# Row numbers of the fetches read straight from the sorted edge list, and the fetch loops written out

### Which function is being tuned?

```python
# layer 0, twice: GAT with 4 heads
e = leaky_relu(a_s[src] + a_d[dst], 0.2)
ex = exp(e - segment_max(e, dst)[dst])
out = segment_sum(h[src] * (ex / segment_sum(ex, dst)[dst])[:, :, None], dst)
# layer 1: plain sum of projected neighbours
out = relu(x @ W1.T + segment_sum((x @ W2.T)[src], dst))
# layer 2: attention with edge features, 1 head
a = leaky_relu(sum((h[src] + edge_attr @ We.T + be) * attn, -1), 0.01)   # then as in layer 0
# layer 3: typed attention with 32 heads, two rounds, rows by (src, edge type)
```

### What does the change do?

In the passes of layers 0, 1 and 2 the copy into `ix`, its ring and its semaphore's use go away. The fetches' address operand is the column of `e_src` itself, and the GpSimd program is written out for the whole pass, with the wait for a free place in the ring kept. Layer 3 (kind "hgt") keeps its copies and its loop; the other engines' programs are unchanged.

```diff
--- before.py
+++ after.py
@@ -629,7 +629,7 @@
     QT = 1 if kind == "ee" else CT // 4
     LT = BF16 if kind == "gat" else F32
     with Phase(core, name) as ph:
-        ix = ph.sb("ix", [128, 2 * NB, CT], I32)
+        ix = ph.sb("ix", [128, 2 * NB, CT], I32) if kind == "hgt" else None
         g = ph.sb("g", [128, NB, CT, max(F + WO, W)])
         here = ph.sb("here", [128, 2, CT, P + 1])
         stage = ph.sb("stage", [P + 1, 2, CT, WO])
@@ -676,7 +676,15 @@
                 for j in range(CT):
                     gp.indirect_dma_start(g[:, b % NB, j, 0:W], None, table,
                                           bass.IndirectOffsetOnAxis(ap=ix[:, b, j:j + 1].bitcast(U32), axis=0)).then_inc(s_g[b % NB], 16)
-            piped(gp, NCH, [(0, indices), (1, gather)], 2 * NB)
+            if kind == "hgt":
+                piped(gp, NCH, [(0, indices), (1, gather)], 2 * NB)
+            else:
+                for k in range(NCH):
+                    if k >= NB:
+                        gp.wait_ge(s_out, CT * (k - NB + 1))
+                    for j in range(CT):
+                        gp.indirect_dma_start(g[:, k % NB, j, 0:W], None, table,
+                                              bass.IndirectOffsetOnAxis(ap=idx[:, k * CT + j:k * CT + j + 1].bitcast(U32), axis=0)).then_inc(s_g[k % NB], 16)
 
         @block.sync
         def _(sp):
@@ -2391,7 +2399,6 @@
     xt, wkv, bkv, gain, qt, bq, w1, w2, b1, b2, mask = (o[n] for n in ("xt", "wkv", "bkv", "gain", "qt", "bq", "w1", "w2", "b1", "b2", "mask"))
     with Phase(core, "l1_edges") as pe_:
         RB = 8
-        ix = pe_.sb("ix", [128, 8, EG], I32)
         g = pe_.sb("g", [128, RB, EG, D])
         here = pe_.sb("here", [128, 4, EG, P])
         y = pe_.sb("y", [P, 4, 512])
@@ -2406,7 +2413,7 @@
         ht = pe_.sb("ht", [128, 2, 2, P])
         out = pe_.psum("out", [P, EG, 512])
         side = pe_.psum("side", [128, 4, 512])
-        s_ix, s_here, s_out, s_added = (pe_.sem(n) for n in ("ix_ready", "here", "out", "added"))
+        s_here, s_out, s_added = (pe_.sem(n) for n in ("here", "out", "added"))
         s_g = [pe_.sem(f"g_in{b}") for b in range(RB)]
         s_kv, s_y, s_sq, s_ve, s_sd, s_ln, s_gram, s_gm, s_a, s_av = (
             pe_.sem(n) for n in ("kv", "y", "sq", "ve", "sd", "ln", "gram", "gm", "a", "av"))
@@ -2420,18 +2427,12 @@
 
         @block.gpsimd
         def _(gp):
-            def indices(i, b):
-                if later(i, RB):
+            for i in range(NG):
+                if i >= RB:
                     gp.wait_ge(s_out, EG * (i - RB + 1))
-                gp.tensor_copy(ix[:, b, :], core.e_src[:, bass.ds(i * EG, EG)]).then_inc(s_ix, 1)
-
-            def gather(i, b):
-                gp.wait_ge(s_ix, i + 1)
-                gp.nop(nofuse=True)
                 for j in range(EG):
-                    gp.indirect_dma_start(g[:, b, j, :], None, table,
-                                          bass.IndirectOffsetOnAxis(ap=ix[:, b, j:j + 1].bitcast(U32), axis=0)).then_inc(s_g[b], 16)
-            piped(gp, NG, [(1, gather), (0, indices)], 8)
+                    gp.indirect_dma_start(g[:, i % RB, j, :], None, table,
+                                          bass.IndirectOffsetOnAxis(ap=core.e_src[:, i * EG + j:i * EG + j + 1].bitcast(U32), axis=0)).then_inc(s_g[i % RB], 16)
 
         @block.tensor
         def _(pe):
```

### What does the profiler show before the change?

One profiled execution on the slowest core, in us unless ns is written; L12 is line 12 of the kernel. 1 busy time (PEld: TensorE's weight loads), 2 busy tenths in 40 slices (PEclk: granted clock), 3 DMA queues, 4 the chain that ended last, 5 costly groups with the idle time before them and its releaser, 6 DMA issues. The chain is left out here.

```text
span 7949.6 us, 108271 instructions
## 1 busy us (share of the span) xinstructions
PE 5184.5 (65%) x21657; PEld 3647.6 (46%) x21658; DVE 4994.5 (63%) x12038; ACT 2383.1 (30%) x5922; POOL 3662.9 (46%) x3784
## 2 busy tenths in 40 slices
PE   4554277747765676675946665776777777776764
PEld 3554144434443654454923344663444444444443
DVE  6787477767776346644166565237999639996453
ACT  0000155325521220001213212223777227772321
POOL 1888277437730146772137720133666116662014
PEclk9999977777787898786956677899999899998787
DMA  1332444324430662334823421774667236772026
GB/s 68 125 126 94 66 125 128 79 67 126 125 61 19 220 214 82 88 90 125 303 62 107 107 45 31 245 229 159 208 209 211 59 108 212 211 211 81 23 92 201
DMA packets 567529, 1020.86 MB, mean 128 GB/s; under 512 B 188186, under 2 KB 328414, under 8 KB 558568
## 3 DMA queue, kind: packets, MB, share of 16 engines
q0 software_dynamic: 191616, 489.64, 22.9%
q1 hardware_dynamic: 345129, 495.90, 19.3%
q10 hardware_dynamic: 30528, 32.52, 1.2%
HBM read 926.84 MB, written 90.26 MB: 128 GB/s over the span
## 5 line engine op out<-in xcount | busy, mean ns | idle before, releaser
L677 POOL DMA_INDIRECT l_hgt_ep_g<-l_tkm,l_hgt_ep_ix x832 | 922.6, 1109 | 445.5 <-PE l_hgt_ep_out L762 241.7
L677 POOL DMA_INDIRECT l_gat_ep_g<-l_gat_th,l_gat_ep_ix x832 | 835.6, 1004 | 240.1 <-issue 230.3
L762 PE MATMUL l_gat_ep_out<-l_gat_ep_g,l_gat_ep_here 128*126 128x264 f32 x1664 | 702.4, 566 | 151.9 <-DVE l_gat_acc L911 142.9
L470 POOL DMA_INDIRECT recs<-place_stage,place_pos x400 | 520.5, 1301 | 143.6 <-issue 135.9
L762 PEld LDWEIGHTS l_gat_ep_out<-l_gat_ep_g,l_gat_ep_here 128*126 128x126 f32 x1664 | 386.9, 263 | 376.7 <-DVE l_gat_acc L911 300.2
L2261 DVE TENSOR_TENSOR f_moe_experts_yb<-f_moe_experts_py,f_moe_experts_b2s 128x256 f32<-128x256 f32 x208 | 88.4, 425 | 718.4 <-PE f_moe_experts_py L2244 703.0
L2212 POOL DMA_INDIRECT f_moe_experts_xg<-f_moe_tx,f_moe_tok x208 | 196.5, 945 | 738.5 <-PE f_moe_experts_px L2225 622.0
L762 PE MATMUL l_hgt_ep_out<-l_hgt_ep_g,l_hgt_ep_here 128*126 128x288 f32 x1664 | 500.5, 424 | 53.0 <-DVE l_hgt_ep_g L897 51.7
L2432 POOL DMA_INDIRECT l_edges_g<-l_table,l_edges_ix x416 | 417.4, 1003 | 180.2 <-issue 100.7
L2235 PE MATMUL f_moe_experts_phid<-f_moe_experts_xt,f_moe_experts_w1b 128*128 128x128 f32 x3392 | 430.7, 282 | 73.4 <-DMA f_moe_experts_b1b<-in_L_ffn_b 62.9
L801 ACT COPY l_gat_ep_stage<-l_gat_ep_out 30x264 f32<-30x264 f32 x832 | 308.0, 371 | 555.8 <-PE l_gat_ep_out L762 543.2
(11 more groups left out here) (592 smaller groups left out, 11696.2 us busy)
## 6 DMA issues: line engine op xcount, KB each, us to landing
l_hgt_ep_hot<-locrow SPq DMA_DIRECT2D x208, 256.0 KB, 4.8
f_moe_experts_w1b<-in_L_ffn_w SPq DMA_DIRECT2D x32, 1024.0 KB
f_moe_experts_w2b<-in_L_ffn_w SPq DMA_DIRECT2D x32, 1024.0 KB
f_moe_experts_w1b<-in_L_ffn_w SPq DMA_DIRECT2D x64, 512.0 KB
f_moe_experts_w2b<-in_L_ffn_w SPq DMA_DIRECT2D x64, 512.0 KB
f_moe_experts_w1b<-in_L_ffn_W SPq DMA_DIRECT2D x56, 512.0 KB
f_moe_experts_w2b<-in_L_ffn_W SPq DMA_DIRECT2D x56, 512.0 KB
l_gat_ep_hot<-locrow SPq DMA_DIRECT2D x104, 256.0 KB
```

Of the source, the lines that this page charges most:

```text
L470: gp.indirect_dma_start(recs, bass.IndirectOffsetOnAxis(ap=pos[:, b, j:j + 1].bitcast(U32), axis=0), stage[:, b, j, :], None).then_inc(sca ...
L677: gp.indirect_dma_start(g[:, b % NB, j, 0:W], None, table, bass.IndirectOffsetOnAxis(ap=ix[:, b, j:j + 1].bitcast(U32), axis=0)).then_inc( ...
L762: pe.matmul(out[:, t % 4, 0:WO], here[:, b % 2, t, :], g[:, b, t, F:F + WO], start=True, stop=True).then_inc(s_out, 1)
```

### How fast was the old version?

| | |
|---|---|
| time, median of 3 | 7957.1 us |
| span of the profiled execution | 7949.6 us |
| PE / DVE / ACT / POOL busy | 5184.5 / 4994.5 / 2383.1 / 3662.9 us |
| two GAT passes, first to last start of a fetch | 946.4 to 2276.1 us, with other work between them |
| layer 1 pass, the same | 3004.1 to 3626.3 us |
| layer 2 pass, the same | 4120.8 to 4646.6 us |

### Did it help?

The edit saved 1.3% of the run time.

The changed kernel takes 7849.99 us, the median of 4 runs (7848.4 to 7871.73), against 7954.35 us before, the median with a fourth run added: the ratio is 0.9868, with a 95% interval of [0.9853, 0.9883], about 104 us less. The profiled executions differ by 7949.6 - 7849.1 = 100.5 us.

A forecast was written before the change was run, and what follows sets the result against it. GpSimd's fetches were taken to bound the GAT and layer 1 passes, with layer 2 close to VectorE's pace. Savings of 41.6 + 65 + 2 = 109 us from 7957.1 gave 7848 us, range 7825 to 7885.

The forecast's parts named there:

- The step that GpSimd sets the pace: GAT and layer 1 are bound by GpSimd's fetches: scores wait 154.3 us for them, TensorE 99.0 us for landed rows.
- The step that the price of a copy in GAT is its time in the row: GAT passes: copies and the gaps behind them go, 0.30 us per fetch stays; 1134.6 to 1093.0 us, 41.6 us less.
- The step that VectorE would take back part of layer 1: Layer 1: GpSimd loses 79.5 us, but VectorE comes near the new pace of 5.2 us a group, so 65 counted.
- Layer 2: Layer 2 pass: runs close to VectorE's own pace, so a few us at most go; 2 us counted.
- The rival, that written-out code would begin each fetch later: 1,664 written-out fetches each begin 0.09 us later for want of code: 150 us more, kernel 7998 us; slower given 0.02.

### Why was the prediction right?

The forecast was 7848 us, between 7825 and 7885; 7849.99 was measured. The forecast took 41.6 us off in layer 0 (GAT), 65 in layer 1 and 2 in layer 2, 109 in all; the stages of the trace lost 20.5, 78.9 and 4.2 us, 104 in all. The direction, the cause and the range were right. That the total came within 2 us is luck: 21 us too many in GAT and 14 too few in layer 1 nearly cancel.

**What made the kernel faster.** The main cause is layer 1. There GpSimd started a copy of the row numbers, waited for it to finish, and only then began the fetches: 0.25 us of copy and 0.76 us of gap a group of four, where now 0.30 us stands, 104 times. With the change in layer 1 alone the kernel took 7880.29 us, 78 us less than before. With the copies kept, but made one group ahead, so that nothing waits for a fresh one, it took 7895.5 us, and the fetches of the pass took 68 us less instead of 85: most of the gain is the wait and not the copy. The same change in layer 0 alone gave 17 us (7941.86).

**The step that GpSimd sets the pace: right.** It stood on the scores' 154.3 us of waiting in GAT, on TensorE's 99.0 us in layer 1, and on GpSimd's next to nothing for free places. In GAT the 20.8 us that GpSimd's own instructions and gaps lost are what the stage lost (20.5); in layer 1 the pass lost 85.3 us between first and last fetch, 79.5 of them as computed and 6 by shorter fetches (417.4 to 411.4 us), whose cause was not looked into; and in layer 3, where GpSimd did wait for places (242.6 us), the same change left the time where it was within the noise (7862.69 against 7849.99 and 7854.59 us).

**The step that the price of a copy in GAT is its time in the row: wrong, 42 us forecast, 20 measured.** The sum took the fetches' 835.6 us as fixed. They grew to 860.9, by 25 us. With the change in GAT alone the kernel took 7941.86 us, 17 us less. A copy of 8 numbers takes 0.2 us when nothing is in its way; its mean of 0.57 us was mostly a wait for VectorE's multiplication of 1.22 us under which it began, 38 us over the 104 copies, and the fetches that moved into its place took over 25 of them. It was shown from three sides: a copy that nothing reads, put back, cost 24 to 28 us and shortened the fetches from 1035 to 1013 ns; with the multiplication's second input moved from SBUF (where the kernel's tiles lie) to PSUM (where TensorE's products go) the copy of the old kernel fell from 567 to 198 ns; and with that, and with an input of the comparison that makes the one-hot matrices moved as well, the fetches took 946 ns and the kernel 7782.41 us. With the multiplication's input in PSUM in both kernels, the change was worth only 3 us between first and last fetch of GAT.

The Trainium skill, "SBUF — State Buffer", section "Who interferes with whom", says that a VectorE instruction with two SBUF inputs contends with a GpSimd instruction that reads SBUF. The traces agree: a fetch took 1035 ns on average with the change, and 946 when the two long operations had one input in PSUM. The same section tells of a probe in which `tensor_tensor` did not stall a DMA, and infers that the writing of descriptors needs only the write interface. The fetches here, which read row numbers as well, were held up by `tensor_tensor`, 1.85 us against 0.95, and for them the measurement decides.

**The step that VectorE would take back part of layer 1: wrong, 65 us counted, 79 measured.** Of 79.5 us of GpSimd's time, 14.5 were struck off, because TensorE's waits for landed rows were only 99.0 us and VectorE looked full while keys and values are made. With layer 1 alone changed the kernel took 78 us less. Windows of the trace from that half of the pass (start and end, length, then busy time and count of PE, its weight loads, DVE, ACT and POOL, granted clock, DMA share and GB/s), before and after, show fetches at full pace there too:

```profile
3100.00:3300.00 200.00, 132.62 (x396) 88.74 (x397) 143.94 (x307) 15.04 (x36) 143.21 (x165) 0.81 0.30 86
```

```profile
2987.00:3187.00 200.00, 144.65 (x448) 90.66 (x448) 153.63 (x330) 16.25 (x38) 154.01 (x152) 0.84 0.35 100
```

Before, the 165 instructions of GpSimd in 200 us are 132 fetches and 33 copies, a group in 6.06 us. After, the 152 fetches are 38 groups, 5.26 us each, which is four times 1.01 us of fetch and 0.30 of gap: GpSimd waited for nothing. The worry about VectorE was not empty, though. What TensorE's products of this pass and their weight loads waited for, first before the change, then after (us, times):

```profile
  DVE l_edges_here L2522: 49.0, 28
```

```profile
  DVE l_edges_here L2523: 150.1, 74
...
  DVE l_acc L2533: 61.2, 75
```

They now wait for VectorE's one-hot matrices and sums where they had waited for rows, so VectorE was close behind. That the ring of 8 groups kept GpSimd from feeling it fits these rows (its waits for a free place are 6.4 us in 21 times, 0.30 each, the usual gap), but no run changed the ring.

**Layer 2: right.** 2 us were counted; the fetches of the pass ran over 520.9 us instead of 525.8, and from their start to the end of the span 4.2 us went. From one trace each that is no more than "a few".

**The rival, that written-out code would begin each fetch later: did not happen.** Written out with its copies kept, the kernel took 7961.91 us, a ratio of 1.0003 [0.9994, 1.0013] to the one before, and with the change the gap between fetches averages 0.30 us over the whole of each pass.

### What carries over to other kernels?

Price a small operation by its time when nothing is in its way, and ask of the rest what it waits for: if that is a shared resource, whatever moves into its place can inherit the wait (25 of 38 us in GAT). On an engine that works in order, a copy made one step ahead costs a fraction of one that the next instruction waits for: of the 85 us that layer 1's pass lost with its copies, 68 went by making them ahead. Where GpSimd's fetches set the pace, look also at what VectorE runs beside them: giving its long operations one input in PSUM instead of two in SBUF took another 72 us off the changed kernel, only in the passes of layer 0. Where GpSimd waited for free buffers (layer 3), taking out the copies and the loop gained nothing that showed.

### What did the runs show of the hardware?

- An indirect fetch of 128 rows occupied GpSimd for 0.946 us (the median in layers 0 to 2). One that began while VectorE ran a long operation with two inputs in SBUF took 1.17 us in the median and up to 1.97; one that had begun before the operation took 0.95.
- The same multiplication with one input in PSUM took the same 1.22 us on VectorE, and the 99 fetches of a pass that began under it took at most 0.95 us.
- A fetch that waited for a copy made just before it on GpSimd began 0.76 us behind the copy (77.7 us over 102 times in layer 1). Where the copy that it needed had been made a chunk earlier, it began 0.16 us behind the newest copy, and behind another fetch 0.30 us.
- Reading the row numbers straight from the long list cost a fetch nothing: the shortest in GAT took 942 ns from the list and 942 from the small ring.
